# One-layer language-model tower: queries and keys of eight heads projected at once, stacked through HBM

### What does this kernel compute?

```python
qkv = x @ W_qkv.T + b_qkv                       # x: layernorm of h, (2, 1024, 512)
qkv = qkv.reshape(B, S, 16, 3 * 32)
q, k, v = jnp.split(qkv, 3, axis=-1)
q, k = _rope(q), _rope(k)                       # pairs (d, d + 16) turned by cos, sin of the position
attn = jnp.einsum('bihk,bjhk->bijh', q, k) * scale
attn = jnp.where(causal[None, :, :, None], -10000.0, attn)
attn = jax.nn.softmax(attn, axis=2)
out = jnp.einsum('bijh,bjhk->bihk', attn, v).reshape(B, S, D)
h = h + out @ W_out.T + b_out
```

### Which lines change?

A projection now covers eight heads (two units) of one sequence's half in two products: one for dimensions 0 to 15 of each head, one for 16 to 31, with the folded weights stored in that order. VectorE multiplies both banks by cos and by sin (four products of 128x512), GpSimd subtracts and adds, ScalarE takes the high part; GpSimd takes the low one (VectorE for the first two projections). Two transfers write 1.5 MB of stacked rows to HBM, and one fetch per unit and projection reads 768 KB (96 rows of four heads by 512) into the stack. The plan has 16 projections for 32; the units go sequence by sequence. The softmax sums, 32 times repeated over partitions, are gathered once each into a 128x16 tile, inverted in one operation, written to HBM and read back spread out; ScalarE copies them out of PSUM. ScalarE also copies all values. The output projection's first beats are spread over the last unit, and the last weight split waits for the last output projection.

```diff
+        def folded(part, j):
+            at = wq[:, part, j * D:(j + 1) * D]
+            return at if j == 2 else at.rearrange("p (g d h) -> p g d h", d=DK, h=2 * HPG)
+        def fold_of(j):
+            return pw[j][:, :] if j == 2 else pw[j][:, :].rearrange("p (g h d) -> p g d h", d=DK, h=2 * HPG)
         def wait_squares(eng, n):
...
                 const["make_later"](pool)
                 root_of(2)
                 root_of(GT - 1)
-                for r in range(2):
-                    for j in range(2):
-                        pool.wait_ge((wqh_ok, wql_ok)[r], j + 1)
-                        src = wq[:, r, j * D:(j + 1) * D].bitcast(F32).rearrange("p (a d) -> p a d", d=DK)
-                        dst = wr[:, r, j * D:(j + 1) * D].rearrange("p (a d) -> p a d", d=DK)
-                        for k in range(2):
-                            pool.tensor_copy(dst[:, :, k * HF:(k + 1) * HF], src[:, :, (1 - k) * HF:(2 - k) * HF]
-                                             ).then_inc(wr_ok, 1)
-                pool.wait_ge(wr_ok, 8)
+                pool.wait_ge(rstd_ok, GT)
...
+        pvs = sb("pvs", [P, 2, QB], F32)
+        sums = sb("sums", [P, 2, QB], F32)
+        few = sb("few", [P, HPG * QB // P], F32)
+        rot = [keep["turned"], sb("rot", [P, 2, 2, QB], F32)[:, :, :, :]]
...
         mv = small[:, 12:16].rearrange("p (u k) -> p u k", u=2)
         rstd = small[:, 16:18].rearrange("p (u k) -> p u k", u=2)
         nhalf, gb = small[:, 18:19], small[:, 19:19 + EXPERTS]
-        FIRST_SPLIT = 10
+        FIRST_SPLIT = TILES - 4
+        LO_DVE = 2
         held = sem("held")
         const_in = sem("const_in")
         const_set = sem("const_set")
...
                     for i, piece in enumerate(own)]
-        BEATS = 4
+        BEATS = 5
         def beat(i):
...
-            out = spread(n, scores_of(0, 0), 0.02, 0.30) + [(0.36, ("maxima", n, 0))]
+            out = []
+            if n + 1 < UNITS:
+                out += spread(n, scores_of(0, 0), 0.02, 0.27) + [(0.33, ("maxima", n, 0))]
+                ends = (0.27, 0.56, 0.88) if n + 2 < UNITS else (0.27, 0.50, 0.72)
+                out += spread(n + 1, scores_of(1, 0), *ends[0:2]) + spread(n + 1, scores_of(1, 1), *ends[1:3])
+                out += [(ends[2] + 0.005, ("combine", n + 1, 0)), (ends[2] + 0.04, ("maxima", n + 1, 1))]
+            if n + 2 == UNITS:
+                out += [(0.0, ("out_load", n, 0))] + [(0.14 + 0.06 * c, ("out_w", n, c)) for c in range(DC)]
+                out += spread(n + 1, scores_of(0, 0), 0.76, 0.93) + [(0.96, ("maxima", n + 1, 0))]
             if n + 1 == UNITS:
-                out += [(0.0, ("out_load", n, 0))] + [(0.12 + 0.06 * c, ("out_w", n, c)) for c in range(DC)]
                 for k, i in enumerate(range(-3, BEATS)):
                     own = beat(i)
-                    out += [(0.40 + 0.085 * (k + j / len(own)), step) for j, step in enumerate(own)]
-                return sorted(out, key=lambda step: step[0])
-            for p, (start, split) in enumerate(((0.0, 0.1), (0.12, 0.22), (0.35, 0.45), (0.55, 0.65))):
-                out += [(start, ("proj", n + 1, p)), (split, ("split", n + 1, p))]
-                out += [(split + 0.02 * (h + 1), ("top", n + 1, (p, h))) for h in range(HPG)]
-            out += spread(n + 1, scores_of(1, 0), 0.42, 0.66) + spread(n + 1, scores_of(1, 1), 0.66, 0.88)
-            out += [(0.885, ("combine", n + 1, 0)), (0.92, ("maxima", n + 1, 1))]
+                    out += [(0.03 + 0.115 * (k + j / len(own)), step) for j, step in enumerate(own)]
+            elif n % 2 == 0:
+                if n > 0:
+                    out += [(0.02, ("fetch", n + 1, p)) for p in range(PROJ)]
+                if n + 2 < UNITS:
+                    for p, (start, split) in enumerate(((0.30, 0.42), (0.62, 0.74))):
+                        out += [(start, ("proj", n + 2, p)), (split, ("split", n + 2, p))]
+            else:
+                out += [(0.02, ("fetch", n + 1, p)) for p in range(2)]
+                for p, (start, split, fetch) in enumerate(((0.0, 0.10, 0.20), (0.30, 0.42, 0.54))):
+                    out += [(start, ("proj", n + 1, p + 2)), (split, ("split", n + 1, p + 2)),
+                            (fetch, ("fetch", n + 1, p + 2))]
             return sorted(out, key=lambda step: step[0])
         def opening():
-            out, value = [("proj", 0, 0), ("proj", 0, 1)], iter(range(TILES))
-            for p in range(PROJ):
-                out.append(("split", 0, p))
-                out += [("top", 0, (p, h)) for h in range(HPG)]
-                out += [("value", 0, next(value)) for _ in range(V_DVE // PROJ)]
-                if p + 2 < PROJ:
-                    out.append(("proj", 0, p + 2))
+            value = iter(range(TILES))
+            out = [("proj", 0, 0), ("proj", 0, 1), ("split", 0, 0)]
             out += [("value", 0, next(value)) for _ in range(2)]
+            out += [("split", 0, 1), ("fetch", 0, 0), ("fetch", 0, 1), ("proj", 0, 2)]
+            out += [("value", 0, next(value)) for _ in range(2)]
+            out += [("split", 0, 2), ("proj", 0, 3)]
+            out += [("value", 0, next(value)) for _ in range(4)]
             for i, piece in enumerate(scores_of(1, 0) + scores_of(1, 1)):
                 out.append(("score", 0, piece))
-                if i % 8 == 5:
+                if i == 2:
+                    out += [("fetch", 0, 2), ("split", 0, 3)]
+                if i == 12:
+                    out.append(("fetch", 0, 3))
+                if i % 5 == 4:
                     out.append(("value", 0, next(value)))
             out += [("combine", 0, 0), ("value", 0, next(value)), ("maxima", 0, 1)]
+            out += [("fetch", 1, p) for p in range(PROJ)]
...
-                eng.wait_ge(v_dve, m + 1)
-            else:
-                eng.wait_ge(v_act, m - V_DVE + 1)
+        def normalise(n, Q):
+            out = [[] for _ in range(14)]
+            for at, what in ((0, "gather"), (6, "rec"), (9, "spread"), (13, "scale")):
+                out[at].append(("norm", n, (Q, what)))
+            return out
...
+                        out.append(step)
+                        if parts:
+                            out += parts.pop(0)
             return out
-        every = [(b, g) for g in range(GROUPS) for b in range(BATCH)]
-        plan = opening()
+        every = [(b, g) for b in range(BATCH) for g in range(GROUPS)]
...
         def landing(n, p):
-            j, k = halves[p]
-            return stacked[j][k][every[n][0]], STACK * (n // 2 + 1)
+            return fetched[n % 2][p], 16 * (n // 2 + 1)
+        def written_of(n, p):
+            return written[p], WRITES * (n // 2 + 1)
         def before(n, p):
             if p >= 2:
-                return landing(n, p - 2)
-            return landing(n - 1, p + 2) if n > 0 else None
+                return written_of(n, p - 2)
+            return written_of(n - 2, p + 2) if n > 0 else None
...
+            eng.wait_ge(*((lo_dve, 2 * o) if o <= LO_DVE else (lo_ok, 2 * (o - LO_DVE))))
+        def room_of(n, p):
+            return rot[(place["proj", n, p] - 1) % 2]
...
                 def step(kind, what, n, b, g):
                     if kind == "split":
-                        stack(n, b, what)
+                        j = halves[what][0]
+                        dst = t["stacks"][n // 2, what].rearrange("(r f) (h n) -> (f h) r n", r=6, n=QB)
+                        src, both, high = room_of(n, what).rearrange("p r a n -> p (r a) n"), (2, 0)[j], (0, 4)[j]
+                        lo_done(sp, n, what)
+                        sp.dma_start(dst[:, both:both + 4, :], src).then_inc(written[what], 16)
+                        sp.dma_start(dst[:, high:high + 2, :], src[:, 0:2, :]).then_inc(written[what], 16)
+                    elif kind == "fetch":
+                        j, k = halves[what]
+                        if n >= 2:
+                            sp.wait_ge(ex, (n - 1) * NH + ST)
+                        sp.wait_ge(*written_of(n, what))
+                        at = n % 2 * HPG
+                        src = t["stacks"][n // 2, what].rearrange("q (h n) -> q h n", n=QB)[:, at:at + HPG, :]
+                        dst = q3t[0:KS, n % 2, k, :, :] if j == 0 else k3t[0:KS, n % 2, :, k * QB:(k + 1) * QB]
+                        sp.dma_start(dst.bitcast(F32), src).then_inc(fetched[n % 2][what], 16)
+                    elif kind == "norm":
+                        Q, what = what
+                        o = half_no(n, Q)
+                        if what == "gather":
+                            sp.wait_ge(sum_out, o + 1)
+                            sp.dma_start(few[:, :], sums[0:P:DK, o % 2, :].rearrange("h (q c) -> h q c", q=DK)
+                                         ).then_inc(few_in, 16)
+                        elif what == "rec":
+                            sp.wait_ge(rec_ok, o + 1)
```

(162 more changed lines are left out.)

73 lines of the change are left out of this document (31 added, 42 removed).

### What did one profiled run look like?

How to read it: one execution, slowest core, us unless ns; L and a number is a source line. 1 busy time by engine, 2 the same in 40 slices (tenths; PEclk the granted TensorE clock), 3 DMA queues, 4 the chain that set the end, 5 groups by cost and what they waited for, 6 DMA issues and landing times.

```text
span 1219.7 us, 19756 instructions
## 1 busy us (share of the span) xinstructions
PE 1151.6 (94%) x6136; PEld 815.1 (67%) x6136; DVE 603.8 (50%) x1322; ACT 533.9 (44%) x969; POOL 379.8 (31%) x376
## 2 busy tenths in 40 slices
PE   5689999999999999997999999999999999999995
PEld 4455544445444445776788888888888888888884
DVE  4476788777777882654763464222332224222221
ACT  4246677676776764443212353222422224222221
POOL 7232333343343311211077113232242233232221
PEclk9798999999999999998999999999999999999998
DMA  5031121121211211422143668333353233233232
GB/s 166 17 71 39 32 60 44 39 52 33 56 37 35 59 48 44 167 111 78 53 143 84 212 223 272 58 55 68 75 139 66 53 57 65 53 59 64 53 61 27
DMA packets 53260, 95.38 MB, mean 78 GB/s; under 512 B 11080, under 2 KB 11336, under 8 KB 53016
## 3 DMA queue, kind: packets, MB, share of 16 engines
q1 hardware_dynamic: 36696, 60.78, 16.0%
q0 software_dynamic: 14144, 28.99, 13.1%
q10 hardware_dynamic: 2304, 4.20, 1.3%
HBM read 49.62 MB, written 27.37 MB: 63 GB/s over the span
## 4 chain that ended last, share of the span: by engine, by line
PE 51%; DVE 1%; DMA 0%; ACT 0%; issue 0%; POOL 0%; ACTq 0%; POOLq 0%; DVEq 0%
PE e_ps_g L46 16%; PE e_ps_u L46 15%; PE e_ps_y L46 15%; PE e_ps_h L1631 3%; PE e_ps_x L1594 2%; DMA out<-shared,e_pairs 0%; POOL out L1555 0%; DVE e_hs L1736 0%; ACT L1290 0%; DVE r_eqt L1317 0%; DVE r_eq L1316 0%; DVE r_gts L1319 0%; DVE r_gt L1315 0%; DVE r_rank L1320 0%; DVE e_xl L1708 0%
## 5 line engine op out<-in xcount | busy, mean ns | idle before, releaser
L1555 POOL DMA_INDIRECT out<-shared,e_pairs x54 | 86.7, 1606 | 336.9 <-ACT shared L1652 301.9
L46 PE MATMUL e_ps_g<-W,e_xh 128*128 (+1 forms) x560 | 181.2, 405 | 2.3 <-DVE e_xl L1708 2.3
L46 PE MATMUL e_ps_y<-W,e_hh 128*128 (+1 forms) x560 | 178.2, 399 | 1.8 <-DVE e_hl L1744 1.8
L46 PE MATMUL e_ps_u<-W,e_xh 128*128 (+1 forms) x560 | 172.5, 389 | 0.0
L1736 DVE TENSOR_TENSOR e_hs<-e_ps_u,e_sg 128x512 f32<-128x512 f32 x70 | 48.4, 691 | 231.4 <-PE e_ps_u L46 231.3
L938 PEld LDWEIGHTS b_sc_t<-W 97*128 97x128 f32 x384 | 68.3, 188 | 137.6 <-ACT b_e L1056 78.4
L938 PE MATMUL b_sc_t<-W 97*128 97x512 f32 (+3 forms) x384 | 145.5, 404 | 8.6 <-ACT b_e L1056 5.8
L1056 ACT ACTIVATE b_e<-b_sc_t 128x512 f32<-128x512 f32 (+3 forms) x256 | 120.2, 486 | 74.3 <-PE b_sc_t L938 71.6
L1121 DVE CUSTOM_DVE_ANT_0 b_ring<-b_ring,mask_q 128x128 f32<-128x128 f32 (+3 forms) x256 | 118.9, 517 | 30.9 <-PE b_ring L918 30.4
L46 PEld LDWEIGHTS e_ps_u<-W,e_xh 128*128 128x128 f32 x560 | 105.1, 188 | 22.1 <-issue 0.3
L1744 DVE TENSOR_TENSOR e_hl<-e_ps_h,e_hh 128x512 fp32r<-128x512 f32 x70 | 48.4, 691 | 136.6 <-ACT e_hh L1693 136.6
(11 more groups left out here) (210 smaller groups left out, 1821.0 us busy)
## 6 DMA issues: line engine op xcount, KB each, us to landing
shared<-in_w SPq DMA_DIRECT2D x14, 1024.0 KB, 8.2
W<-W SPq DMA_DIRECT2D x128, 64.0 KB, 2.0
W<-b_lo SPq DMA_DIRECT2D x128, 64.0 KB, 2.0
out<-shared SPq DMA_DIRECT2D x32, 256.0 KB, 2.8
shared<-in_wg SPq DMA_DIRECT2D x7, 1024.0 KB, 8.3
xn<-shared SPq DMA_DIRECT2D x16, 256.0 KB, 2.1
shared<-out ACTq DMA_DIRECT2D x16, 256.0 KB, 3.2
shared<-in_qkv_w SPq DMA_DIRECT2D x12, 256.0 KB, 3.7
```

What stands on the lines that cost most here:

```text
L46: last = pe.matmul(out, l, r, start=(i == 0), stop=(i == len(terms) - 1))
L1555: pool.indirect_dma_start(out=t["out"], out_offset=bass.IndirectOffsetOnAxis(ap=pairs[:, a.at, 0:1], axis=0), in_=y[:, a.u, :], in_offset= ...
```

### How fast was the old version?

| what | value |
|---|---|
| median of 3 timed runs | 1224.78 us (1223.68 to 1228.75) |
| profiled execution | 1221.78 us, span 1219.7 us |
| PE (TensorE) busy | 1151.6 us, 94% |
| DVE (VectorE) busy | 603.8 us, 50% |
| ACT (ScalarE) busy | 533.9 us, 44% |
| POOL (GpSimd) busy | 379.8 us, 31% |
| mean DMA rate | 78 GB/s |

### Faster or slower?

Change in run time: +3.2%.

The changed kernel took 1265.99 us (median of 4 runs, 1260.28 to 1270.28) against 1226.76 us (1223.68 to 1229.25): 1.032 times the time of before, 95% interval 1.030 to 1.035, so 39 us slower.

The account below looks back on a forecast made before the run. The prediction took TensorE as the limit between the opening of the attention and the output projection (busy 48.86 of 50 us); it summed -22 - 2 + 10 + 2 = -12 us to 1212 us, range 1200 to 1226.

Parts of the forecast that it names:

- The work taken from TensorE: Attention to output projection, where TensorE is full: 16 projections of 1.36 us vanish, 22 us less.
- The opening: Before the first scores: two projections are written to HBM and fetched, and rotation products lengthen the chain; 10 us charged.
- values cover a part of the wait: In the opening: the write, 8 to 10 us, and fetch, 5 to 6 us, were to be partly covered by values.
- queues that stand behind large fetches, and the later last weight split, cost 2 us more: Transfer queues behind large fetches and the last weight split coming later: 2 us added.
- idle time that would shrink: TensorE's idle 1.1 us in 50, attention to output projection, shrinks as other engines get lighter: 2 us less.
- The way to "slower": Gathered sums queue behind fetches, VectorE holds back score banks: 2.5 us per 14 halves, 35 us more, 1247 us; slower 0.12.

### Why was the prediction wrong?

The forecast was 1212 us (1200 to 1226), 12 us faster; measured were 1266 us, 39 us slower.

**The work taken from TensorE: right.** The forecast took 16 projections of 1.36 us from a stretch in which TensorE is full, 22 us. The page counts 96 matrix products fewer, six for each projection, and in the two profiles the work at full clock there fell from 448.3 to 425.0 us, by 23.3 us (by 17.8 us in the kernel with the reciprocals in place, which multiplies the same).

**The opening: right in size.** 10 us were charged for the way through HBM before the first score. From the first projection to the first transposed score it took 39.1 us before and 50.2 us after, 11.1 us more. The forecast let values cover a part of the wait; they covered little: ScalarE, which copies them, stood in order behind a projection that waited for the first write to land, and TensorE stood 9.70 us there.

**The step that failed: "queues that stand behind large fetches, and the later last weight split, cost 2 us more".** Another 2 us were taken off for idle time that would shrink, so the forecast left the waiting as it was. Measured, between the opening and the experts TensorE idled 29.9 us more and lost 30.7 us more to a halved clock, 60.6 us in all. With the reciprocals' transfers taken out 17.2 us of this remained (9.7 us idle, 7.5 us of clock); so some 43 us belong to the reciprocals' way through HBM, which the sum had no term for, and to the clock, which it did not count.

**The main cause is the reciprocals' way through HBM, above all the shape of its last transfer.** With VectorE inverting the sums in place again and all else as changed, the kernel took 1232.5 us: 33 of the 39 us are gone. With only that last transfer, one row of 512 for each of four heads repeated over 32 partitions, sent as four transfers of one head each, it took 1235.8 us: 30 us are gone. Sent at once it needs, from issue until GpSimd multiplies, 5 to 6 us with no write before it and 8 to 10.5 us behind a write of stacks, where other transfers of 256 KB land in 2.0 to 3.9 us. GpSimd works in order and stands before the multiplication that needs it; the masks that it has to apply next come late, and TensorE, which waits for them, stands 3.5 to 4.9 us in each of units 1, 3 and 5 (a unit is four heads of one sequence, 0 to 7). While the transfer runs, the fetches of the stacks are late too, and TensorE stands 3.3 and 2.7 us in units 2 and 4. With the fetches of units 2 to 7 left out and the reciprocals in place the kernel took 1231.7 us, the same as with the fetches: these large transfers, which the eye falls on first, hold nothing up by themselves.

The Trainium skill's page "DMA: Bandwidth & Descriptors" (section "Why a DMA increments its semaphore by 16 and not by 1") says that a transfer runs on the largest number of DMA engines, up to 16, that divides the slowest dimension of both its sides; by that the one transfer, whose source begins with a dimension of four, runs on 4 engines, and each of the four on 16. The runs agree: 5.6 against 3.4 us, fetches less late, and, while the one transfer moved with nothing large beside it, a mean busy share of the 16 DMA engines of 0.24 and 0.26, which is that of four, against 0.41 for the four transfers. Which engines moved what, no view here shows.

**SyncE's order is a second part.** SyncE issues in order, and in the odd units the transfer went out 7.1 us after the reciprocals were stored, because the wait for a split's low part stood between, and then behind that split's writes. With ScalarE issuing the small transfers it went out after 2.6 us and ahead of the writes, and the kernel took 1250.8 us, 15 us less. The same page (section "Issuing engines are not separate DMA queues") says that issuing from several engines saves only the time that the sequencer takes to issue; here it saved more, since one sequencer's wait no longer held up another's transfer. The two cures do not add: together they took 1244.7 us.

**The clock about doubled the price of the gaps.** Before, TensorE stood at most 2.18 us at a time from 100 to 540 us and had 1.00 throughout. After a gap of 3.69 us at 404 us it was busy without a break, and from 411 to 421 us the granted clock was still 0.50. Summed up, each us of idle time that the change added cost another us of clock; a single gap cost anything from 1.5 us (after 4.94 us) to 8.5 us (after 3.69 us), and the 2.18 us of before cost none.

**The way to "slower" was named nearly right.** The forecast gave 12% to the gathered sums standing behind fetches and VectorE holding back the scores, 1247 us. The round trip was the place; the engine that held TensorE was mostly GpSimd with its masks, the transfer was the way back and not the gather, and the clock was not counted. Once it came as the forecast had it: the last gather stood behind 3 MB of weights, VectorE waited 7.26 us for it and TensorE stood 4.21 us. No run moved that gather alone.

**What eats the gain even without the late transfers.** With reciprocals in place the kernel is still 7 us slower than before, although TensorE has 18 us less work from the opening to the experts (430.5 against 448.3). The profile shows the opening's 9.5 us, and 9.7 us more idle time and 7.5 us more lost to the clock behind it: gaps of 0.3 to 0.7 us where VectorE, with four rotation products and the row maxima, holds the score banks, and gaps of 3.51 and 2.69 us between the last beats of the output projection, where the weight splits now stand (1.49 us twice before). These two causes are read from the traces; no run took them away.

### What carries over to other kernels?

A small transfer that an in-order engine waits for is costed by its own shape and by what its issuing engine waits for before it, not by its bytes: write a repeated read so that its first dimension is long (here one transfer for each row), and put no foreign wait ahead of it. Work saved on an engine that is never idle is worth its time only as long as nothing opens gaps in it; where TensorE ran at the full clock throughout, price new gaps of some us twice, as the sum of them came out here. When a change adds both large and small transfers, try the small ones first.

### What did the runs show of the hardware that was not expected?

Transfers of 256 KB landed in 2.0 to 3.9 us (medians) in other shapes, while the one transfer whose source begins with four rows took 4.7 to 5.3 us from issue to use where nothing large ran beside it (in the kernel with the fetches of units 2 to 7 left out), with about a quarter of the DMA engines' time in use. And the return to the full clock took longer than the gap before it: after 3.69 us of standing, TensorE worked at 0.50 for more than 10 us, though it was busy all the time; after another gap, of 4.94 us, it was back at 1.00 within about 5 us. Nor does the clock fall only behind long gaps: in the profile of the kernel with one transfer for each head it was 0.50 for some 10 us from 163 us on, and in the 20 us before that TensorE had stood no more than 0.74 us at a time.
